# Two attentions in front of two mixtures of experts: sums by a column of ones, and the order of z, splits and choice

## The chip, the cores and the metric

One Trainium2 chip, all eight cores. The batch of 128 sequences is split, 16 to a core; no core talks to another. The metric is the time of the slowest core in microseconds (us).

## The reference

Two layers, each a gated cross attention and a gated mixture of experts, all in float32. x is (128, 64, 128), the context as well.

```python
x = x + tanh(g_xattn[0]) * attention_0(layernorm(x), ctx)     # 16 heads of 8, softmax over 64 keys, q/k/v with biases
x = x + tanh(g_ffn[0]) * experts_0(layernorm(x))              # 32 experts of width 64 and a shared one; 4 of 8 groups, then top 8
x = x + tanh(g_xattn[1]) * attention_1(layernorm(x), ctx)     # 16 heads of 64, mask on keys, output matrix and bias
x = x + tanh(g_ffn[1]) * experts_1(layernorm(x))              # 8 experts of width 512, top 2, exact gelu

attn = softmax(q @ k.T / sqrt(8));  out = attn @ v            # attention_0, per head
```

The router of experts_0 takes the sigmoid of 32 logits, sums groups of four, keeps four groups, takes the eight largest scores and divides them by their sum. The router of experts_1 takes the two largest of eight logits and the softmax of the two.

## The kernel before

Each core has 1024 tokens: 8 tiles of 128 (two sequences of 64 in a tile), 4 pairs of tiles, 2 groups of four tiles. The engines' programs are written out by hand, with a semaphore for each hand-over; each engine works through its own list in order. The four stages are blocks with a barrier after each: attention_0 (pair by pair), experts_0 and experts_1 (group by group, TensorE full), attention_1 (pair by pair).

**attention_0.** TensorE turns z (the normalized x), projects q and k into `early` and `late`, and makes scores per tile (L717). VectorE takes the maximum over 64 keys (L522) and subtracts it (L526), ScalarE takes the exponential (L626), VectorE sums it and takes the reciprocal (`denominators`, L532, L534), GpSimd multiplies (`normalize`, L463). TensorE turns the result (`turn`, L727), ScalarE copies it out of PSUM (L619), TensorE weighs the values (L741: 8 products with weights of 128 by 32 in `vz`, which holds the values of two sequences with zeros between), ScalarE copies (`keep_heads`, L632), and 8 products with a matrix of ones, `place`, bring the heads into the order of x (`output`, L751). A pair's probabilities are turned in the iteration of the next pair. Beside this the weights of the later stages are loaded in chunks by SP and split into a rounded part and a remainder (float32 products of large matrices are made from three products of such parts): for experts_0 `weights_high` on ScalarE (L637) and `weights_low` on GpSimd (L468), for attention_1 both parts on GpSimd (`attention_parts`, L480, L482).

At the end of the stage the router of experts_0 chooses for group 0: layer norm of group 0 with a root made from integer operations (`variance`, L67 to L75; `scale`, L92 to L104), z (`normalize`, L114), turned (L145), logits (L162), sigmoid (`score`, L225), and the choice on VectorE (`score_groups` to `over_their_sum`, L230 to L256, with comparisons L182 and L183). Pair 3's update of x is made at the start of experts_0 (L981), ahead of the first down product.

**attention_1.** For each pair: scores (L1331, with the mask L1321), softmax with sums and a normalization on GpSimd (L1110), q, keys and values of the next pair in chunks through three banks (`ORDER`), turned probabilities, weighed values (L1353), high and low part of the result (`output_high` L1245 on ScalarE, `output_low` L1169 on VectorE), and the output product of the last pair (L1362). VectorE copies the values out of PSUM (`keep_values`, L1141). z of pair i + 1 is made and turned between the two scores of pair i. GpSimd splits w1 of experts_1 in eight chunks (`split`, L1124, L1126), 2, 3 and 3 of them after the normalizations of pairs 0, 1 and 2. In pair 3 the router of experts_1 chooses on VectorE; its second half stands behind the update of pair 2.

**experts_1.** 32 steps per group; `combine` (L1585, L1589) adds an expert's result. During group 0, z of group 1 is made, and its low part (L155) follows `combine` at step 13; TensorE makes the logits at step 16.

Of the kernel before, what the change touches and what calls it, by code (L numbers as in the profile page):

```python
# [260 lines left out]
class Front1(Front):  # L261
# [13 lines left out]
    def compare_logits(self, dve, n, bank):  # L275
        dve.wait_ge(self.logits_mm, n + 1)
        dve.tensor_copy(self.logit[:, :, :], bank[:, 0:4 * E1].rearrange("p (t e) -> p t e", t=4)).then_inc(self.read_logits, 1)
        dve.drain()
        self.compare(dve, self.logit[:, :, :])
# [90 lines left out]

def attention_0(nc, s, a):
# [4 lines left out]
    with ExitStack() as ctx:  # L376
# [9 lines left out]
        qk_in, v_in = sb("qk_in", [P, 2 * D + 6]), sb("v_in", [P, 5 * D])  # L386
        wq, wk, bq, bk, head_mask = [qk_in[:, at:at + n] for at, n in ((0, D), (D, D), (2 * D, 1), (2 * D + 1, 1), (2 * D + 2, 4))]
        wv, place = v_in[:, 0:D], v_in[:, D:5 * D].rearrange("p (b h g r d) -> p b h g r d", b=2, h=2, r=2, d=8)
        bv, bq_masked = sb("bv", [P, D]), sb("bq_masked", [P, 4])
        z, zT = sb("z", [P, 2, D]), sb("zT", [P, 2 * P])  # L390
        qm, kz = sb("qm", [P, 4, 4, S]), sb("kz", [P, 4, 4, S])
        vz = sb("vz", [P, 2, 2, 8, 2, 16])
        top, den, rden = sb("top", [P, 2, 16]), sb("den", [P, 2, 16]), sb("rden", [P, 2, 16])
        below_top = sb("below_top", [P, 2, 8 * P])
        probs, probsT = sb("probs", [P, 2, 8 * P]), sb("probsT", [P, 2, 8 * P])
        heads = sb("heads", [P, 2, 2, 2, S])
# [10 lines left out]
        loaded, loaded_too, rest_loaded, gates_loaded = sem("loaded"), sem("loaded_too"), sem("rest_loaded"), sem("gates_loaded")  # L407
# [3 lines left out]
        k_mm, qk_mm, qk_ready, v_mm, v_ready = sem("k_mm"), sem("qk_mm"), sem("qk_ready"), sem("v_mm"), sem("v_ready")  # L411
        scores_mm, shifted, exped = sem("scores_mm"), sem("shifted"), sem("exped")
        den_ready, normed = sem("den_ready"), sem("normed")
        pT_mm, pT_ready = sem("pT_mm"), sem("pT_ready")
        heads_mm, heads_ready, y_mm, x_new = sem("heads_mm"), sem("heads_ready"), sem("y_mm"), sem("x_new")
# [4 lines left out]
        front = scores[:, 0, 0, :, :, :].rearrange("p g b j -> p (g b j)")  # L420
# [6 lines left out]
        then = [(s.ctxT[:, q_rows:], a["ctxT"][:, q_rows:]), (v_in[:, :], a["v_in"]), (bv[:, :], a["bv0"].partition_broadcast(P))]  # L427
# [3 lines left out]

        def keys_of(k):

            return early[:, 2 * P:4 * P] if k else late[:, 0:2 * P]

        @block.sync
        def _(sp):
            sp.dma_start(s.x[:, 0:2, :], a["x"][:, 0:2, :]).then_inc(x_in[0], 16)
            for dst, src in first_on_sync:
                sp.dma_start(dst, src).then_inc(loaded, 16)  # L440
            sp.dma_start(s.x[:, 2:NT, :], a["x"][:, 2:NT, :]).then_inc(x_in[1], 16)
            for dst, src in then:
                sp.dma_start(dst, src).then_inc(loaded_too, 16)
            for k in range(2):
                sp.dma_start(attn_staging[:, k, :], a["w_attn"][:, k * 1024:(k + 1) * 1024]).then_inc(attn_loaded[k], 16)
            for dst, src in rest:
                sp.dma_start(dst, src).then_inc(rest_loaded, 16)
            for k in range(2):
                sp.dma_start(staging[:, k, :], a["w_moe0"][:, k * CHUNK0:(k + 1) * CHUNK0]).then_inc(w_loaded[k], 16)
            for k in range(2, 4):  # L450
                sp.wait_ge(attn_split, k - 1)
                sp.dma_start(attn_staging[:, k % 2, :], a["w_attn"][:, k * 1024:(k + 1) * 1024]).then_inc(attn_loaded[k % 2], 16)
            for k in range(2, 5):
                sp.wait_ge(w_split, k - 1)
                sp.dma_start(staging[:, k % 2, :], a["w_moe0"][:, k * CHUNK0:(k + 1) * CHUNK0]).then_inc(w_loaded[k % 2], 16)

        @block.gpsimd
        def _(pool):
            def normalize(i):
                for t in range(2):  # L460
                    pool.wait_ge(den_ready, 2 * i + t + 1)
                    p = probs[:, t, :].rearrange("p (g j) -> p g j", j=S)
                    pool.tensor_tensor(p, p, rden[:, t, :].unsqueeze(2).broadcast_to([P, HEADS, S]), ALU.mult).then_inc(normed, 1)  # L463

# [28 lines left out]
            pool.memset(kz[:, :, :, :], 0.0)  # L493
# [16 lines left out]
        def _(dve):  # L510
# [51 lines left out]
            for i in range(N):  # L562
# [4 lines left out]
                if i > 0:  # L567
                    values(i - 1)
# [1185 lines left out]
```

## Time and profile before

| | us |
|---|---|
| time, median of 3 runs | 387.12 (386.07 to 387.59) |
| time of the profiled execution | 388.21 |
| its span, slowest core (core 3) | 386.3 |
| spans of the eight cores | 378.8 to 386.3 |
| mean granted TensorE clock of the cores | 0.925 to 0.948 |
| busy: TensorE, VectorE, ScalarE, GpSimd | 327.3, 285.5, 214.5, 141.7 |
| chain that ended last: share of TensorE | 18% of the span, all of it after 284 us |

The span is the time from the first to the last instruction of a core. "Busy" counts the instructions' own time, and an operation that is held up after its start counts as busy. "Idle before" is how long the engine stood before an instruction, and behind the arrow who released it. A float32 product appears as two records. A granted clock of 1 is 2.4 GHz, 0.5 is 1.2 GHz.

### The profile page before, as it was taken

To read this page: it belongs to the slowest core of one execution; us is meant where nothing else is said; L and a number is where in the kernel's file an instruction comes from. 1 tells how busy PE (TensorE), PEld (TensorE's weight loads), DVE (VectorE), ACT (ScalarE), POOL (GpSimd) and SP (SyncE) were. 2 spreads that over 40 slices of the span, in tenths; PEclk is the share of its full clock that TensorE was granted. 3 is DMA by queue.
4 is the path that set the end of the run, shared out by engine and by line. 5 is a ranking of instruction groups with operands and counts; after the bars stand their busy time and mean duration, and the time that the engine had idled before them with its cause. 6 is when DMAs were issued, how large, how long until landed. Compare 5 with 4: busy or idle time off the path is not lost. (4 is left out here: it accounts for less than half of the span.)

```text
span 386.3 us, 7104 instructions; the slowest of 8 cores (378.8 to 386.3 us)
## 1 busy us (share of the span) xinstructions
PE 327.3 (85%) x2682; PEld 262.5 (68%) x2682; DVE 285.5 (74%) x569; ACT 214.5 (56%) x364; POOL 141.7 (37%) x107
## 2 busy tenths in 40 slices
PE   0658987649999999999996998949599899999994
PEld 0447765437786777687774977837488677888883
DVE  2587768887958758744898758898728869777776
ACT  1676775624574543554570653713647667877770
POOL 3477874541544654542093466852200000000000
PEclk9978989588999999999996998968879989999998
DMA  4830412000000000001103012200007000420000
GB/s 121 221 136 7 127 61 68 2 1 3 0 0 3 0 1 2 0 1 61 50 7 105 2 58 67 78 24 0 2 3 218 2 0 1 162 59 28 2 0 27
DMA packets 7569, 16.50 MB, mean 43 GB/s; under 512 B 2016, under 2 KB 2656, under 8 KB 7536
## 3 DMA queue, kind: packets, MB, share of 16 engines
q1 hardware_dynamic: 5952, 11.80, 10.3%
q0 software_dynamic: 1152, 4.19, 3.4%
q8 instruction: 21, 0.34, 0.4%
q10 hardware_dynamic: 432, 0.07, 0.1%
q14 instruction: 12, 0.10, 0.1%
HBM read 15.50 MB, written 0.56 MB: 42 GB/s over the span
## 5 line engine op out<-in xcount | busy, mean ns | idle before, releaser
L915 POOL TENSOR_TENSOR e_hidden_lo<-e_hidden,e_hidden_hi 128x512 fp32r<-128x512 f32 x32 | 41.6, 1301 | 52.7 <-ACT e_hidden_hi L928 52.4
L1548 ACT ACTIVATE e_active<-e_up,b_sb 128x512 f32<-128x512 f32 x64 | 44.1, 693 | 21.3 <-PE e_up L1513 19.3
L1579 DVE TENSOR_TENSOR e_hidden_lo<-e_active,e_hidden_hi 128x512 fp32r<-128x512 f32 x64 | 43.7, 691 | 16.3 <-ACT e_hidden_hi L1539 14.7
L993 DVE TENSOR_TENSOR e_raised<-e_up,e_gated 128x512 f32<-128x512 f32 (+1 forms) x34 | 23.4, 689 | 22.0 <-PE e_up L843 16.6
L938 ACT ACTIVATE e_gated<-e_gate 128x512 f32<-128x512 f32 (+1 forms) x34 | 20.2, 595 | 24.6 <-PE e_gate L843 24.5
L928 ACT ACTIVATE e_hidden_hi<-e_hidden 128x512 fp32r<-128x512 f32 x34 | 21.3, 629 | 19.4 <-DVE e_hidden L975 19.2
L1539 ACT ACTIVATE e_hidden_hi<-e_active 128x512 fp32r<-128x512 f32 x48 | 30.1, 626 | 0.0
L1110 POOL TENSOR_TENSOR a_probs<-a_probs,a_rden 128x512 f32<-128x512 f32 x16 | 16.4, 1048 | 32.0 <-DVE a_rden L1164 32.0
L1511 PE MATMUL e_up<-zT_hi,w_hi 128*128 128x512 f32 x64 | 25.9, 405 | 0.3 <-PEq L1060 0.3
L1512 PE MATMUL e_up<-zT_lo,w_hi 128*128 128x512 f32 x64 | 25.8, 403 | 0.0
L1513 PE MATMUL e_up<-zT_hi,w_lo 128*128 128x512 f32 x64 | 25.7, 402 | 0.0
L717 PE MATMUL a_scores<-a_kz,a_qm 128*128 128x256 f32 x64 | 20.5, 477 | 3.2 <-ACT a_qm L612 3.2
L1261 ACT ACTIVATE a_probs<-a_probs 128x1024 f32<-128x1024 f32 x8 | 8.5, 1061 | 24.0 <-DVE a_probs L1157 24.0
L975 DVE TENSOR_TENSOR e_hidden<-e_spread,e_raised 128x512 f32<-128x512 f32 x32 | 21.8, 680 | 0.0
L463 POOL TENSOR_TENSOR a_probs<-a_probs,a_rden 128x1024 f32<-128x1024 f32 x8 | 15.2, 1902 | 17.2 <-DVE a_rden L534 17.2
L1141 DVE COPY a_values<-a_work 128x512 f32<-128x512 f32 x16 | 10.7, 681 | 11.4 <-PE a_work L1311 11.3
L717 PEld LDWEIGHTS a_scores<-a_kz,a_qm 128*128 128x128 f32 x64 | 14.6, 239 | 6.4 <-ACT a_qm L612 3.9
L841 PE MATMUL e_gate<-zT_hi,w_hi 128*128 128x512 f32 (+1 forms) x34 | 14.4, 422 | 4.6 <-PEq L376 4.6
L1126 POOL TENSOR_TENSOR w_lo<-a_staging,w_hi 128x1024 fp32r<-128x1024 f32 x6 | 14.2, 2371 | 8.4 <-issue 8.4
L468 POOL TENSOR_TENSOR w_lo<-a_staging,w_hi 128x1280 fp32r<-128x1280 f32 x5 | 14.6, 2935 | 0.0
L1331 PEld LDWEIGHTS a_scores<-a_keys,fa_q 64*64 64x64 f32 x512 | 11.6, 182 | 4.3 <-issue 4.3
L1511 PEld LDWEIGHTS e_up<-zT_hi,w_hi 128*128 128x128 f32 x64 | 12.1, 190 | 3.6 <-issue 0.6
(259 smaller groups left out, 993.3 us busy)
## 6 DMA issues: line engine op xcount, KB each, us to landing
a_staging<-in_w_moe POOLq DMA_DIRECT2D x8, 512.0 KB, 3.9
e_spread<-f_rows SPq DMA_DIRECT2D x16, 256.0 KB, 6.5
a_staging<-in_w_moe SPq DMA_DIRECT2D x5, 640.0 KB, 6.6
fa_q<-in_w_attn SPq DMA_DIRECT2D x4, 512.0 KB, 7.3
out<-x_sb SPq DMA_DIRECT2D x2, 256.0 KB, 2.0
x_sb<-in_x SPq DMA_DIRECT2D x1, 384.0 KB, 8.2
ctxT_sb<-in_ctxT SPq DMA_DIRECT2D x1, 384.0 KB, 8.2
a_v_in<-in_v_in SPq DMA_DIRECT2D x1, 320.0 KB, 8.8
```

What stands on the lines that cost most here:

```text
L717: last = pe.matmul(scores[:, t, half, :, b, :], q, kz[:, 2 * t + b, :, :], start=True, stop=True)
L915: pool.tensor_tensor(hidden_lo[:, g % RING, :], hidden[:, g % RING, :], hidden_hi[:, g % RING, :].bitcast(F32), ALU.subtract).then_inc(hid ...
L928: act.activation(hidden_hi[:, g % RING, :], hidden[:, g % RING, :], ACT.Copy, bias=0.0).then_inc(hidden_hi_ready, 1)
L938: act.activation(gated[0:m, g % 2, :], gate[0:m, g % 2, :], ACT.Silu, bias=0.0).then_inc(gated_ready, 1)
L975: dve.tensor_tensor(hidden[:, g % RING, :], spread[:, j % 2, :], raised[:, g % 2, :], ALU.mult).then_inc(hidden_ready, 1)
L993: dve.tensor_tensor(raised[0:m, g % 2, :], up[0:m, g % 2, :], gated[0:m, g % 2, :], ALU.mult).then_inc(raised_ready, 1)
L1511: pe.matmul(up[:, q % 4, :], w_hi, z_hi, start=True, stop=False)
L1512: pe.matmul(up[:, q % 4, :], w_hi, z_lo, start=False, stop=False)
L1513: pe.matmul(up[:, q % 4, :], w_lo, z_hi, start=False, stop=True).then_inc(up_mm, 1)
L1539: act.activation(hidden_hi[:, g % RING, :], active[:, g % 4, :], ACT.Copy, bias=0.0).then_inc(hi_ready, 1)
L1548: act.activation(active[:, q % 4, :], up[:, q % 4, :], ACT.Gelu, bias=s.b1[:, q:q + 1]).then_inc(active_ready, 1)
L1579: dve.tensor_tensor(lo, active[:, g % 4, :], hi.bitcast(F32), ALU.subtract).then_inc(lo_ready, 1)
```

## The change

attention_0: the values get a ninth column of ones per head (`values_and_one`), so weighing gives the sum of the exponentials as well; weighing takes the turned probabilities as weights, 64 by 64, and moves nine columns: 32 products per tile, which land in the order of x in `late`. Sums, reciprocals and normalization of probabilities, `keep_heads`, `place` and `output` are gone. The new class `Weighted` divides by the ninth column in the update of x. The loop goes by tiles: the scores of the next tile are made before a tile is turned. `qm` and `kz` are double, the loads are reordered, and GpSimd's splits no longer stand between normalizations. In experts_0 the last pair's update uses `Weighted`.

attention_1: z of pairs 2 and 3 is made and turned a pair earlier, for pair 2 at the end of iteration 0, for pair 3 in iteration 1; z of the experts at the end of iteration 2. Values 0 and 1 of each next pair and the late ones of the last are copied by ScalarE. GpSimd splits one chunk ahead of everything, and holds chunk 1 and chunk 6 back until VectorE has finished a layer norm (`chained`). The router's choice is finished before the update. experts_1: the low part of z goes ahead of `combine`.

```diff
+class Weighted:
+    def __init__(self, nc, s, ctx):
+        self.s = s
+        self.sums = s.late[:, 0:2 * 9 * HEADS].rearrange("p (t h d) -> p t h d", t=2, d=9)
...
+    def add(self, dve, k):
+        dve.reciprocal(self.over[:, :, :, :], self.sums[:, :, :, 8:9])
+        dve.drain()
+        return dve.tensor_tensor(self.mean[:, :, :, :], self.sums[:, :, :, 0:8],
+                                 self.over[:, :, :, :].broadcast_to([P, 2, HEADS, 8]), ALU.mult)
+
+    def into_x(self, dve, k):
+        xt = self.s.x[:, 2 * k:2 * k + 2, :]
+        dve.drain()
+        dve.scalar_tensor_tensor(out=xt, in0=self.mean[:, :, :, :].rearrange("p t h d -> p t (h d)"),
+                                 scalar=self.s.gates[:, 0:1], in1=xt, op0=ALU.mult, op1=ALU.add)
...
@@ attention_0, SP @@
+            for dst, src in values_in:
+                sp.dma_start(dst, src).then_inc(wv_loaded, 16)
             sp.dma_start(s.x[:, 2:NT, :], a["x"][:, 2:NT, :]).then_inc(x_in[1], 16)
             for dst, src in then:
                 sp.dma_start(dst, src).then_inc(loaded_too, 16)
+            sp.dma_start(staging[:, 0, :], a["w_moe0"][:, 0:CHUNK0]).then_inc(w_loaded[0], 16)
+            for dst, src in rest:
+                sp.dma_start(dst, src).then_inc(rest_loaded, 16)
+            sp.dma_start(staging[:, 1, :], a["w_moe0"][:, CHUNK0:2 * CHUNK0]).then_inc(w_loaded[1], 16)
...
+                if k < 4:
+                    sp.wait_ge(attn_split, k - 1)
+                    sp.dma_start(attn_staging[:, k % 2, :], a["w_attn"][:, k * 1024:(k + 1) * 1024]).then_inc(attn_loaded[k % 2], 16)
@@ attention_0, GpSimd @@
+            weights_low(0)
+            weights_low(1)
             attention_parts(0)
-            for i in range(N):
-                normalize(i)
-                weights_low(i)
-                if i < N - 1:
-                    attention_parts(i + 1)
-            weights_low(N)
+            weights_low(2)
+            attention_parts(1)
+            weights_low(3)
+            attention_parts(2)
+            weights_low(4)
+            attention_parts(3)
@@ attention_0, VectorE @@
+            softmax_shift(0)
+            dve.wait_ge(wv_loaded, 16 * len(values_in))
+            values(0)
+            normalize_pair(2)
+            for tile in range(TILES):
+                i = tile // 2
+                if tile % 2 == 0 and i > 0:
+                    update(i - 1)
+                if tile + 1 < TILES:
+                    softmax_shift(tile + 1)
+                if tile % 2 == 0 and i + 1 < N:
+                    values(i + 1)
+                if tile == 1:
+                    normalize_pair(3)
+                if tile == 4:
                     s.ln.variance(dve, 0, 4)
                     s.ln.scale(dve, 0, 4)
                     f0.normalize(dve, 0)
+                if tile == 5:
+                    f0.low_part(dve, 0, front)
@@ attention_0, ScalarE @@
+            normalized_transposed(1)
+            exponential(0)
+            queries(1)
+            keys(1)
+            weights_high(0)
+            for tile in range(TILES):
+                i = tile // 2
+                keep_turned(tile)
+                if tile % 2 and i + 2 < N:
+                    queries(i + 2)
+                if tile == 5:
+                    f0.high_part(act, 0, front)
+                if tile + 1 < TILES:
+                    exponential(tile + 1)
+                if tile % 2 and i + 2 < N:
+                    keys(i + 2)
+                if tile in (0, 2, 4, 5):
+                    weights_high((0, 2, 4, 5).index(tile) + 1)
+                if tile % 2 == 0 and i + 2 < N:
+                    normalized_transposed(i + 2)
+                if tile == TILES - 2:
+                    f0.score(act, 0, front)
+                    act.activation(s.scratch[:, :], s.scratch[:, :], ACT.Silu, bias=0.0)
@@ attention_0, TensorE: weighing and the loop @@
                 for half in range(2):
+                    for g in range(4):
+                        for r in range(2):
+                            head, at = 4 * g + 2 * half + r, (4 * half + g) * P + r * S
+                            for b in range(2):
+                                rows = slice(S * b, S * b + S)
+                                last = pe.matmul(late[rows, 9 * (HEADS * t + head):9 * (HEADS * t + head) + 9],
+                                                 probsT[rows, t, at:at + S], values_and_one[rows, i % 2, t, head, :],
+                                                 start=True, stop=True)
...
+            for tile in range(TILES):
+                i = tile // 2
+                if tile + 1 < TILES:
+                    score(tile + 1)
+                turn(tile)
+                if tile % 2 == 0 and i + 1 < N:
+                    project_v(i + 1)
+                if tile % 2 and i + 2 < N:
+                    project_qk(i + 2)
+                if tile == 5:
+                    pe.wait_ge(v_ready, N)
+                    f0.turn_z(pe, 0, front)
+                if tile == 6:
+                    pe.wait_ge(rest_loaded, 16 * len(rest))
+                    f0.logits(pe, 0, front)
+                weigh_values(tile)
+                if tile % 2 == 0 and i + 2 < N:
+                    turn_z(i + 2)
@@ experts_0, VectorE @@
-            dve.scalar_tensor_tensor(out=xt, in0=attended.rearrange("p (t c) -> p t c", t=2), scalar=s.gates[:, 0:1], in1=xt,
-                                     op0=ALU.mult, op1=ALU.add).then_inc(attended_added, 1)
+            s.weighted.add(dve, PAIRS - 1).then_inc(attended_added, 1)
+            s.weighted.into_x(dve, PAIRS - 1)
@@ attention_1, GpSimd @@
+                if k == 1:
+                    pool.wait_ge(chained, 1)
                 if k == 6:
+                    pool.wait_ge(chained, 2)
                     pool.wait_ge(fa.q_mm, 4 * N)
...
-            for i in range(N):
-                normalize(i)
-                for k in ((0, 1), (2, 3, 4), (5, 6, 7), ())[i]:
+            for i in range(-1, N):
+                if i >= 0:
+                    normalize(i)
+                for k in ((0,), (1, 2), (3, 4, 5), (6, 7), ())[i + 1]:
@@ attention_1, VectorE @@
                     s.ln.scale(dve, 4, 4)
+                    dve.drain().then_inc(chained, 1)
                 if last:
+                    f1.copy_logits(dve, 0, for_experts)
+                    f1.compare_logits(dve)
+                    f1.count_before(dve)
+                    f1.choose_two(dve)
                 if i > 0:
                     update(i - 1)
...
                     s.ln.scale(dve, 0, 4)
+                    dve.drain().then_inc(chained, 1)
+                if i == 1:
+                    fa.normalize(dve, 3)
+                if i == 1:
+                    fa.low_part(dve, 3, turned)
...
+                    if i == 0:
+                        fa.normalize(dve, 2)
...
+                    if i == N - 2:
+                        f1.normalize(dve, 0)
@@ attention_1, ScalarE @@
+                if not last:
+                    keep_values(i + 1, 0)
+                    keep_values(i + 1, 1)
                 output_high(i, 1)
@@ attention_1, TensorE @@
                 if last:
+                    f1.logits(pe, 0, for_experts)
...
+                if i == 1:
+                    pe.wait_ge(x_new, 1)
+                    fa.turn_z(pe, 3, turned)
...
                 weigh_values(i, 1)
+                if i == 0:
+                    pe.wait_ge(experts_added, 1)
+                    fa.turn_z(pe, 2, turned)
@@ experts_1, VectorE @@
                     low(g)
+                    if g == 13:
+                        f1.low_part(dve, 1, turned[:, :])
                     if g % 4 == 1 and g > 8:
                         combine(g // 4 - 2)
```

## Rows read from the trace of the kernel before

**Rows 1.** Busy time by stage: length, busy us of each engine (instructions), granted clock, DMA share

```profile
0.00:86.80 86.80, 54.66 (x437) 42.67 (x437) 61.96 (x131) 49.14 (x84) 51.88 (x35) 0.88 0.29 83
...
178.90:284.50 105.60, 88.44 (x1442) 75.96 (x1442) 80.47 (x136) 48.10 (x80) 48.20 (x40) 0.87 0.13 42
```

**Rows 2.** Timeline of TensorE, first attention: start us, us from first to last, what, idle before

```profile
26.89 3.62 PE L717 MATMUL a_scores<-a_kz,a_qm 128*128 128x256 f32 x8
...
39.80 1.89 PE L717 MATMUL a_scores<-a_kz,a_qm 128*128 128x256 f32 x8
...
41.62 0.65 PE L741 MATMUL late<-a_probsT,a_vz 128*32 128x128 f32 x16
...
42.20 1.09 PE L727 MATMUL a_turned<-ident_sb,a_probs 128*128 128x128 f32 x8
...
43.44 0.97 PE L751 MATMUL late<-a_v_in,a_heads 128*64 128x64 f32 x16
...
52.10 3.43 PE L717 MATMUL a_scores<-a_kz,a_qm 128*128 128x256 f32 x8
...
86.79 0.77 PE L841 MATMUL e_gate<-zT_hi,w_hi 128*128 128x512 f32 x1 [4.62 <-PEq L376]
```

**Rows 3.** Timeline of ScalarE, first attention

```profile
12.60 1.94 ACT L612 ACTIVATE a_qm<-a_early,a_bq_masked,a_qk_in 128x256 f32<-128x256 f32 x4
...
21.00 1.06 ACT L626 ACTIVATE a_probs<-a_below_top 128x1024 f32<-128x1024 f32 x1 [2.03 <-DVE a_below_top L526]
...
26.64 1.28 ACT L637 ACTIVATE w_hi<-a_staging 128x1280 fp32r<-128x1280 f32 x1
...
40.03 1.09 ACT L619 ACTIVATE a_probsT<-a_turned 128x512 f32<-128x512 f32 x2
```

**Rows 4.** Timeline of VectorE, first attention

```profile
42.47 1.23 DVE L522 TENSOR_REDUCE a_top<-a_scores 128x16 f32<-128x1024 f32 x1
...
65.31 0.16 DVE L92 TENSOR_SCALAR ln_rstd<-ln_var 128x4 int32<-128x4 int32 x1
...
67.94 1.11 DVE L114 TENSOR_SCALAR z<-x_sb,ln_mean,ln_rstd 128x128 f32<-128x128 f32 x4
...
75.37 3.07 DVE L182 TENSOR_TENSOR larger<-f_groups 128x256 f32<-128x256 f32 x1
...
81.55 0.43 DVE L189 TENSOR_TENSOR equal<-equal,tri_sb 128x256 f32<-128x256 f32 x1
...
86.13 0.29 DVE L256 TENSOR_TENSOR f_masked<-f_masked,f_total 128x128 f32<-128x128 f32 x1 [0.38 <-issue]
```

**Rows 5.** Timeline of GpSimd, end of the first attention

```profile
75.27 5.92 POOL L468 TENSOR_TENSOR w_lo<-a_staging,w_hi 128x1280 fp32r<-128x1280 f32 x2
```

**Rows 6.** Timeline of TensorE, second attention: small products

```profile
198.03 1.16 PE L1353 MATMUL a_scores<-a_pT,a_values 64*64 64x64 f32 x64
...
268.16 0.96 PE L162 MATMUL a_work<-f_router,zT 128*128 128x8 f32 x8
```

**Rows 7.** Timeline of VectorE, second attention: the layer norm

```profile
195.45 0.95 DVE L67 TENSOR_TENSOR ln_mean<-ln_stats 128x4 f32<-128x4 f32 x1
...
198.86 2.23 DVE L92 TENSOR_SCALAR ln_rstd<-ln_var 128x4 int32<-128x4 int32 x1
```

**Rows 8.** Timeline of TensorE, second attention and second experts: waits

```profile
205.52 0.50 PE L1309 MATMUL a_work<-attn_hi,cT_hi 128*128 128x512 f32 x1 [2.75 <-DVE a_values L1141]
...
233.07 0.55 PE L343 MATMUL late<-ident_sb,fa_z 128*128 128x128 f32 x2 [1.78 <-DVE fa_z L114]
...
255.29 1.19 PE L1321 MATMUL a_scores<-mask_add,pick 128*128 128x512 f32 x2 [4.03 <-DVE a_o_lo L1169]
...
278.94 0.55 PE L1362 MATMUL late<-a_o_hi,attn_hi 128*128 128x256 f32 x1 [2.29 <-DVE a_o_lo L1169]
...
307.09 1.06 PE L162 MATMUL late<-f_router,zT 128*128 128x8 f32 x8 [1.60 <-DVE zT_lo L155]
...
308.75 0.63 PE L1513 MATMUL e_up<-zT_hi,w_lo 128*128 128x512 f32 x1
```

More of the change, by code:

```diff
@@ L419, in attention_0 @@
         f0 = s.f0
-        front = scores[:, 0, 0, :, :, :].rearrange("p g b j -> p (g b j)")
+        front = early[:, :]
         attn_staging = s.fa.q[:, :, :].rearrange("p (u c) t -> p u (c t)", u=2)
@@ L430, in attention_0, with values_of @@
                 (s.b_out[:, :], a["bo1"]), (mask_rows[:, :], a["mask"])]
+        TILES = 2 * N
         def keys_of(k):
             return early[:, 2 * P:4 * P] if k else late[:, 0:2 * P]
+        def values_of(k):
+            return early[:, 0:2 * P] if k else late[:, 2 * P:4 * P]
         @block.sync
@@ L512, in values @@
                 dve.wait_ge(v_mm, k + 1)
-                for b in range(2):
-                    rows = slice(64 * b, 64 * b + 64)
-                    v = early[rows, 0:2 * P].rearrange("p (t a c) -> p t a c", t=2, c=16)
-                    bias = bv[rows, :].rearrange("p (a c) -> p a c", c=16).unsqueeze(1).broadcast_to([64, 2, 8, 16])
-                    last = dve.tensor_tensor(vz[rows, k % 2, :, :, b, :], v, bias, ALU.add)
-                last.then_inc(v_ready, 1)
-            def softmax_top(i, t):
-                dve.wait_ge(scores_mm, 2 * i + t + 1)
-                dve.tensor_reduce(top[:, t, :], scores[:, t, :, :, :, :].rearrange("p h g b j -> p (h g b) j"), X, ALU.max)
+                v = values_of(k).rearrange("p (t h d) -> p t h d", t=2, d=8)
@@ L523, in softmax_top, with softmax_shift @@
+                bias = bv[:, :].rearrange("p (h d) -> p h d", d=8).unsqueeze(1).broadcast_to([P, 2, HEADS, 8])
+                dve.tensor_tensor(values_and_one[:, k % 2, :, :, 0:8], v, bias, ALU.add).then_inc(v_ready, 1)
+            def softmax_shift(tile):
+                t = tile % 2
+                above = scores[:, t, :, :, :, :].rearrange("p h g b j -> p (h g b) j")
+                dve.wait_ge(scores_mm, tile + 1)
+                dve.tensor_reduce(top[:, t, :], above, X, ALU.max)
                 dve.drain()
[L525 to L527 removed]
+                if tile > 1:
+                    dve.wait_ge(exped, tile - 1)
+                dve.tensor_tensor(below_top[:, t, :].rearrange("p (g j) -> p g j", j=S), above,
@@ L541, in update @@
+                s.weighted.into_x(dve, k)
                 dve.drain()
@@ L735, in weigh_values @@
                     if i > 0:
[L736 removed]
+                        pe.wait_ge(y_read, i)
+                pe.wait_ge(pT_ready, 2 * tile + 2)
                 for half in range(2):
[L738 to L752 removed]
+                    for g in range(4):
[6 more added lines that the diff above has]
+                                                 start=True, stop=True)
                 last.then_inc(y_mm, 1)
@@ L1273, in _ @@
                         keep_keys(i + 1, c)
+                if i == 1:
+                    fa.high_part(act, 3, turned)
+                if last:
+                    for c in range(V_LATE, 4):
+                        keep_values(i, c)
                 for t in range(2):
```

303 lines of the change are left out of this document (87 added, 216 removed).

## The prediction

> **What bounds the kernel now.** I read the cores first: all eight lie between 378.8 and 386.3 us, the profiled one is the slowest, so the sum is made on it. Then the busy time by stage. The kernel has four stages with a barrier between them: first attention to 86.8 us, first experts to 178.9, second attention to 284.5, second experts to the end. In the first attention TensorE is busy 54.7 of 86.8 us, in the second 88.4 of 105.6 at a mean clock share of 0.87 [rows 1]; the experts are full of TensorE. What can be saved lies in the two attentions.
>
> The timeline of TensorE in the first attention shows three parts. The first scores of pair 1 start at 26.89, of pair 2 at 39.80, of pair 3 at 52.10: a period of 12.6 us. TensorE's own work in it, read from the starts at full clock (2.4 GHz), is per tile 1.8 for scores, 0.6 for weighing, 0.95 for the turn, 0.9 for the output [rows 2], and by my estimate 2.0 per pair for projections and z, whose operands are of like size: 10.5 of 12.6. From 52.10 to the next stage at 86.79 are 34.7 us, nearly three periods for one pair of scores, half a pair of backlog and the router's choice. There VectorE ends last: its comparisons at 75.37 and 78.37 take 3.07 and about as much again, where the next operation of that shape takes 0.43, and exactly there GpSimd runs two weight splits from 75.27 to 81.19 [rows 4, 5]. So operations that read only SBUF wait while GpSimd works. Without that the choice (75.37 to 86.42) would last 11.05 - 2 x 2.65 = 5.7 us.
>
> In the second attention the same collision appears in the layer norm: one addition of four columns takes 0.95, a shift 2.23 [rows 7], while the whole root needs 2.63 where nothing collides (65.31 to 67.94) [rows 4]. TensorE's waits for VectorE are 2.75, 1.78, 4.03 and 2.29 us [rows 8]. A clock share of 0.87 over 105.6 us is 27 us at the lower level (1.2 GHz), which can cost up to half of itself, 13.7 us.
>
> **First attention, the loop.** VectorE loses, per tile, the sum (a reduction like the 1.23 one [rows 4]) and a small reciprocal; GpSimd loses its normalization; VectorE gains per pair a reciprocal of 32 columns and a product over 256 (0.2 to 0.5 each, between the smallest root step and the 0.43 of the row with 256). It is then at about 8 us per pair and bounds nothing. TensorE loses 0.6 + 0.9 per tile and gets 32 small products, 64 records: weights 64x64, nine columns moving, on two of the array's four quarters. No row shows this form. From below: the weighing of the second attention, 64 records on four quarters in 1.16 us to the end of the last, 17 ns from one to the next. From above: a load of 128 columns with only eight moving: eight in 0.96, some 112 ns each, so half the width 56 ns, 3.6 us per tile if none overlap [rows 6]. I take 28 ns, 1.8 us per tile, since two quarters can overlap: 0.3 us more than what goes.
> The Trainium skill (TensorEngine Tiling, Performance Considerations) counts some 60 cycles for every matmul and advises against tiling where the dimension is small already. By it the 64 records would take 1.6 us at 2.4 GHz; the row of 17 ns is below that rule, and the sum by it would be 8 x 0.2 = 1.6 us lower.
> The period: scores, turn, projection, weighing 1.8 + 0.95 + 1.1 + 1.8 = 5.65, then scores, turn, a wait of 1.4 for keys and copies on ScalarE (its order is queries, exponential, keys, copies: 1.94 + 1.06 + 1.9 + 1.1 [rows 3], keys taken as dear as queries), weighing 1.8, z 0.35: 6.3; with gaps 12.15. Over two periods that is 0.9 less.
>
> **Its start** gets longer. Before, ScalarE did the first exponential at 21.00. Now it is followed by queries 1.9, keys 1.9 and the high part 1.28 before it copies turned probabilities (27.1, to 28.2) [rows 3]; weighing of tile 0 and the turn of z come before the next scores, at 28.2 + 2 to 4 (the clock was low here) = 31.6 against 26.89: +4.7. So pair 3 starts its scores at 31.6 + 24.3 = 55.9, 3.8 late. The reordered loads are hidden: x of the later pairs has two small loads more in front of it, but its root waits for ScalarE anyway, which is at queries until 14.5 [rows 3]; a longer delay would show one for one at the second z. On SP's queue the later chunks now wait for the splits of both kinds in turn; each is used one or two tiles after its buffer comes free, about a landing time and more.
>
> **Its end.** From 55.9: scores and a turn to 58.4. TensorE then waits for the router's z. On VectorE norm, root and z (some 1.0, 2.63, 1.11) come after the shift of tile 5 (53.9) and values; uncovered they end at 59.1. But GpSimd's two last but one splits now fall on them, about 6.5 us of work by the 2.96 of one [rows 5] and a smaller one, and I expect z at 63 (59.1 to 65 are the bounds). Then z, weighing, scores of tile 7 to 67.4, its shift 70.6 (after the update, 1.9), exponential 71.7, sigmoid with its table 73.5, the choice 5.7 without collision, 79.2; with one operation of GpSimd still in the way and the barrier 80.5. The last copies and weighing of tile 7 lie beside the choice. Before: 86.8. **Term: -6.3**, bounds -11 (z at 59, records at 17 ns) and +6 (loads in series, first rival). In the next stage the last pair's update has two more operations before its first down product: +0.4.
>
> **Second attention.** Work moved: values 0 and 1 of each pair from VectorE to ScalarE, which has room (48 of 105.6 us) [rows 1]; z made one pair ahead; splits of GpSimd held until the norm is done. Each hold queues the later splits, the loads issued after them and the next normalization behind it on GpSimd. Terms:
> - the wait of 2.75 for the values' copy shrinks to 1.3, as VectorE is free some 3 us earlier and then z of pair 2 comes first: -1.5, and the scores behind it -1.1
> - 1.78 for z of pair 3 disappears, being made a pair early: -1.8
> - 4.03 for low parts behind a blocked norm: -4.0; its successor is z for the experts, made just before, during the held splits: +1.8
> - the choice no longer stands between the last weighing and its low parts, while GpSimd still paces the last turns and the 2.29 before the output stay: -1.0
> - the lower clock, in my reading, follows such waits; with three of them gone or short I take back 5.4 of the 13.7.
> **Term: -13.0**, bounds -4 (splits late, clock not better) and -19.
>
> **Second experts.** The low part of z moves before a combination of two operations. TensorE waited 1.60 for it, and the products behind it took 0.63 at the lower clock [rows 8]. -1.4, and -1.1 for the clock. **Term: -2.5**, bounds 0 and -3.3.
>
> **Sum.** -6.3 + 0.4 - 13.0 - 2.5 = -21.4 on a profiled execution of 388.2 us (span 386.3, 1.9 around it). The median of the runs is 387.1: 387.1 - 21.4 = 365.7, forecast 366.
>
> **Rivals.**
> - Weight loads do not overlap: 56 ns per record, 8 x 1.8 = 14.4 us more in the first attention, less 2 hidden behind ScalarE: 378. For it: 112 ns for the wide load. Against: 17 ns in the second attention [rows 6]. The Trainium skill (TensorE: Matmul & The Clock Gate, LDWEIGHTS) gives a load its columns over 1.2 per ns, 53 ns here, which would be this case if nothing overlapped.
> - The held splits are late: GpSimd waits for VectorE as VectorE for it, so a split can take twice its work, and now three stand before pair 2's normalization. The turns wait there and the last split runs to the end of the stage; second attention gains 4 instead of 13: 375.
> - The other side: TensorE drops to its lower clock in the loop of the first attention, because nine-column products keep it little at work. Its work of 2 x (1.8 + 0.95 + 1.8) + 2.0 = 11.1 per pair at full clock doubles: 22.2 against 12.15, four pairs 40, less some 7 of slow time already in it: 366 + 33 = 399, slower. It decides from about 2.6 pairs at the lower level. For it: pair 3's scores already fell to it at 52.10 (3.43 instead of 1.89) [rows 2]. Against: its busy share rises.
> - Nothing collides: z at 59, no wait in the second attention, clock full: 353.
> - The choice is not shortened because attention ends later than I think, so that part of the change does nothing: inside the forecast's own range, 359 to 372.
>
> **Chances.** Forecast 0.66, serial loads 0.12, late splits 0.12, low clock 0.04, no collision 0.06. The range leaves out the low clock, half of the fastest case and the outermost of the serial one: 355 to 379. A difference under 0.5% (2 us) can't be told here from none. Faster 0.93, same 0.02, slower 0.05.
>
> **What would show it.** First attention ending near 80 with 64 small records in about 1.8 us per tile (1.1 or 3.6 shows the bounds); pair 3's first scores near 56; comparisons of 0.4 us in the choice; the norms of the second attention in under 4 us and its end 13 us sooner; no 1.6 wait before the router's second product. The prediction fails if the start loses more than 5 us, if GpSimd's splits only collide elsewhere, or if the clock gets worse.

## The result, and the profile after

The changed kernel takes 377.25 us (median of 4 runs, 376.22 to 378.25) against 387.25 for the kernel before: a ratio of 0.9753, 95% interval 0.9728 to 0.9777. It is faster, as forecast, but by 10 us where 21.4 were forecast (366; range 355 to 379).

Where they went is read from the stages. The table takes, on each of the eight cores, the start of the stage's first product and gives the median over the cores (us):

| | first attention ends | first experts | second attention | second experts |
|---|---|---|---|---|
| before | 84.9 | 93.0 | 103.6 | 101.2 |
| after | 87.5 | 92.9 | 94.7 | 97.7 |
| difference | +2.7 | 0.0 | -9.0 | -3.4 |
| forecast | -6.3 | +0.4 | -13.0 | -2.5 |

So two terms missed: the first attention by 9 us, with the wrong sign, and the second by 4. The forecast was worked out on core 3 of the kernel before, whose first attention ended at 86.8, 1.9 later than the median core. Against the profiled core after, which ended it at 87.5, the first miss is 7 us and not 9. The same stages on the profiled core (core 2; columns: length, busy us of each engine with its instructions, granted clock, share and rate of DMA), the counterpart of [rows 1]:

```profile
0.00:87.50 87.50, 62.39 (x692) 53.23 (x692) 52.47 (x116) 45.97 (x76) 36.81 (x27) 0.83 0.27 79
87.50:180.50 93.00, 90.10 (x390) 68.81 (x391) 66.34 (x156) 47.20 (x82) 41.62 (x32) 0.97 0.00 1
180.50:277.40 96.90, 83.45 (x1442) 72.25 (x1443) 73.45 (x128) 51.90 (x89) 48.63 (x40) 0.95 0.15 45
```

In the first attention TensorE is busy 62 us in place of 55 and its granted clock falls from 0.88 to 0.83. In the second the clock rises from 0.87 to 0.95.

**First attention.** TensorE's timeline, start and duration in us, against [rows 2]:

```profile
31.70 3.35 PE L727 MATMUL a_scores<-a_kz,a_qm 128*128 128x256 f32 x8
...
42.72 2.04 PE L754 MATMUL late<-a_values_and_one,a_probsT 64*64 64x9 f32 x64 [0.49 <-ACT a_probsT L636]
...
45.03 3.51 PE L727 MATMUL a_scores<-a_kz,a_qm 128*128 128x256 f32 x8
...
58.18 3.47 PE L727 MATMUL a_scores<-a_kz,a_qm 128*128 128x256 f32 x8
61.44 1.29 PE L738 MATMUL a_turned<-ident_sb,a_probs 128*128 128x128 f32 x8
67.54 1.09 PE L145 MATMUL a_early<-ident_sb,z 128*128 128x128 f32 x4 [4.81 <-DVE z L114]
68.56 3.59 PE L754 MATMUL late<-a_values_and_one,a_probsT 64*64 64x9 f32 x64
72.07 3.72 PE L727 MATMUL a_scores<-a_kz,a_qm 128*128 128x256 f32 x8
...
83.62 3.59 PE L754 MATMUL late<-a_values_and_one,a_probsT 64*64 64x9 f32 x64 [2.96 <-ACT a_probsT L636]
87.54 0.76 PE L832 MATMUL e_gate<-zT_hi,w_hi 128*128 128x512 f32 x1 [0.33 <-PEq L400]
```

Pair 1 starts at 31.70, where 31.6 was forecast. The 64 nine-column records take 2.04 us to the end of the last at full clock (the next work starts 1.97 later: 31 ns from one to the next) and 3.6 at the low one. Then come the losses: the scores at 45.03 and 58.18 run at the low clock, and TensorE waits 4.81 us for the router's z, after which weighing and scores take 3.6 and 3.7 in place of 2.0. Why z is late stands in the timelines of VectorE and GpSimd:

```profile
59.18 2.85 DVE L104 SCALAR_TENSOR_TENSOR ln_rstd<-ln_step,ln_rstd 128x4 f32<-128x4 f32 x1
62.10 0.90 DVE L100 SCALAR_TENSOR_TENSOR ln_step<-ln_rstd 128x4 f32<-128x4 f32 x1
63.08 0.16 DVE L102 TENSOR_TENSOR ln_step<-ln_step,ln_var 128x4 f32<-128x4 f32 x1
63.32 2.17 DVE L104 SCALAR_TENSOR_TENSOR ln_rstd<-ln_step,ln_rstd 128x4 f32<-128x4 f32 x1
...
66.28 1.12 DVE L114 TENSOR_SCALAR z<-x_sb,ln_mean,ln_rstd 128x128 f32<-128x128 f32 x4
...
81.14 0.28 DVE L230 TENSOR_REDUCE f_groups<-f_scored 128x32 f32<-128x128 f32 x1 [2.77 <-ACT f_scored L225]
81.50 0.43 DVE L182 TENSOR_TENSOR larger<-f_groups 128x256 f32<-128x256 f32 x1
```

```profile
59.12 2.88 POOL L493 TENSOR_TENSOR w_lo<-a_staging,w_hi 128x1280 fp32r<-128x1280 f32 x1 [7.13 <-ACT w_hi L648]
61.95 1.04 POOL L505 CAST attn_hi<-fa_q 128x1024 fp32r<-128x1024 f32 x1
63.13 2.34 POOL L507 TENSOR_TENSOR attn_lo<-fa_q,attn_hi 128x1024 fp32r<-128x1024 f32 x1
```

Three operations on four columns, 0.16 us each when alone, take 2.85, 0.90 and 2.17: each began while a split was running and ended with it. That is 5.4 us of holding. The collision with the choice, on the other hand, is gone: its comparison takes 0.43 where it took 3.07 [rows 4]. The stage ends with two things almost at once: the choice at 86.88 and the last weighing at 87.21.
The Trainium skill (SBUF — State Buffer, SBUF: two separate sides) says that whichever of GpSimd's operation and a VectorE operation with two SBUF inputs comes first keeps the shared ports for the whole instruction. The rows above agree (2.85 beside a split of 2.88).

**Second attention.** On VectorE, and what GpSimd does meanwhile (against [rows 7, 8]):

```profile
237.31 3.98 DVE L67 TENSOR_TENSOR ln_mean<-ln_stats 128x4 f32<-128x4 f32 x1
...
247.66 4.78 DVE L114 TENSOR_SCALAR z<-x_sb,ln_mean,ln_rstd 128x128 f32<-128x128 f32 x4
```

```profile
237.22 4.04 POOL L1102 TENSOR_TENSOR a_probs<-a_probs,a_rden 128x512 f32<-128x512 f32 x4
245.20 1.04 POOL L1119 CAST attn_hi<-a_staging 128x1024 fp32r<-128x1024 f32 x1 [3.94 <-DVEq L1199]
246.46 2.38 POOL L1121 TENSOR_TENSOR attn_lo<-a_staging,attn_hi 128x1024 fp32r<-128x1024 f32 x1 [0.22 <-issue]
248.79 1.03 POOL L1119 CAST attn_hi<-a_staging 128x1024 fp32r<-128x1024 f32 x1
249.98 2.38 POOL L1121 TENSOR_TENSOR attn_lo<-a_staging,attn_hi 128x1024 fp32r<-128x1024 f32 x1 [0.16 <-issue]
```

The last splits were held until the statistics were done, and start exactly then, at 245.20; z of the experts comes behind four low parts and runs into them (4.78 for 1.1 of work). TensorE's longest waits in this stage (us in total, times, longest):

```profile
PE a_work L145 <- DVE z L114: 4.1, 1, 4.1
PE a_scores L1357 <- POOL a_probs L1102: 2.4, 6, 0.5
PE late L1378 <- DVE a_o_lo L1166: 2.1, 1, 2.1
PE a_scores L1337 <- DVE a_o_lo L1166: 1.5, 3, 0.9
```

The 2.75 for the values of [rows 8] is gone. Of the 4.03 for low parts three short waits of 1.5 in all are left, and 0.5 of the 1.78 for z of the next pair. The wait for z of the experts has grown: in the kernel before the same product waited 1.2 us,

```profile
PE a_work L145 <- DVE z L114: 1.2, 1, 1.2
```

and now it waits 4.1. On the profiled cores TensorE stood idle 17.2 us of this stage before and 13.4 after, and its busy time fell by 5.0 (88.44 to 83.45, the same number of records).

### The profile page after: what moved, and what is told of

Its sections match the earlier page's. It is cut to its first block and busy times, and to the rows that moved or that the text cites. A ratio compares the mean times of both kernels' runs of the same rounds, so it can differ in the third digit from the quotient of the medians.

```text
span 375.1 us, 7599 instructions; the slowest of 8 cores (370.1 to 375.1 us)
## 1 busy us (share of the span) xinstructions
PE 328.6 (88%) x2938; PEld 269.0 (72%) x2938; DVE 269.7 (72%) x549; ACT 214.9 (57%) x364; POOL 127.1 (34%) x99
## 5 line engine op out<-in xcount | busy, mean ns | idle before, releaser
L1564 ACT ACTIVATE e_active<-e_up,b_sb 128x512 f32<-128x512 f32 x64 | 43.9, 690 | 17.2 <-PE e_up L1529 14.8
L727 PE MATMUL a_scores<-a_kz,a_qm 128*128 128x256 f32 x64 | 23.7, 536 | 3.2 <-ACT a_qm L626 3.2
L754 PE MATMUL late<-a_values_and_one,a_probsT 64*64 64x9 f32 x512 | 20.9, 220 | 5.8 <-ACT a_probsT L636 5.7
L754 PEld LDWEIGHTS late<-a_values_and_one,a_probsT 64*64 64x64 f32 x512 | 20.3, 167 | 7.6 <-ACT a_probsT L636 3.9
L493 POOL TENSOR_TENSOR w_lo<-a_staging,w_hi 128x1280 fp32r<-128x1280 f32 x5 | 14.4, 2889 | 31.8 <-ACT w_hi L648 31.8
L727 PEld LDWEIGHTS a_scores<-a_kz,a_qm 128*128 128x128 f32 x64 | 16.8, 274 | 7.1 <-ACT a_qm L626 3.9
L548 DVE TENSOR_REDUCE a_top<-a_scores 128x16 f32<-128x1024 f32 x8 | 9.7, 1217 | 14.3 <-PE a_scores L727 14.3
L636 ACT ACTIVATE a_probsT<-a_turned 128x512 f32<-128x512 f32 x16 | 8.6, 591 | 14.1 <-PE a_turned L738 14.0
```

The lines of the kernel that those rows point to most:

```text
L727: last = pe.matmul(scores[:, t, half, :, b, :], q, kz[:, i % 2, 2 * t + b, :, :], start=True, stop=True)
L754: last = pe.matmul(late[rows, 9 * (HEADS * t + head):9 * (HEADS * t + head) + 9], probsT[rows, t, at:at + S], values_and_one[rows, i % 2, ...
L1564: act.activation(active[:, q % 4, :], up[:, q % 4, :], ACT.Gelu, bias=s.b1[:, q:q + 1]).then_inc(active_ready, 1)
```

## The experiments

All ratios are to the kernel before on the same chip, with 95% intervals; stage lengths are medians over the eight cores, as above.

**old_first.** The changed kernel with `attention_0`, the handover in `experts_0` and the weights' layout of the kernel before.

> The changed kernel with the first attention of the kernel before (and its handover to the first experts); second attention and second experts as changed. Theory (the trace after: the first attention ends at 87.5 us in place of 86.8, the first experts take 0.9 us more, all the gain is behind 180 us): 375.7 us, 1.5 below the changed kernel's 377.3. Rival (the new first attention does give the six microseconds that were forecast, and the stages behind it lose them): about 383.5.

Measured: 374.8 us, 0.9675 (0.9648 to 0.9702). The stages: 84.8, 92.7, 95.2, 98.0. The new first attention made the kernel slower by 0.8%; all the gain is behind it. The rival is out.

**z_first.** What collides with the router's z is held.

```diff
             attention_parts(1)
+            pool.wait_ge(z_made, 1)
             weights_low(3)
...
                     f0.normalize(dve, 0)
+                    dve.drain().then_inc(z_made, 1)
```

> GpSimd's fourth low part and third attention split of the first attention wait until the router's z is made. Theory (collision): the normalisation that ran from 57.2 to 67.4 us ends at about 62.9, TensorE's wait of 4.8 us for it falls under 1, the clock does not fall there, so that the weighing and the scores behind it take 2.0 us each in place of 3.6 and 3.7: the stage ends 5 to 7 us earlier, 371.5 in all. Rival A (the small products bring the clock down by themselves): the wait goes but the cold spell stays, 374. Rival B (the router's choice ends the stage by the sigmoid, whatever z does): 377.

Measured: 372.8 us, 0.9613 (0.9582 to 0.9644), by the ratios 5.4 us below the changed kernel; the first attention ends at 80.1, 7.4 earlier. TensorE on the profiled core (core 5), no wait before z, and full clock behind it:

```profile
63.43 0.60 PE L145 MATMUL a_early<-ident_sb,z 128*128 128x128 f32 x4
64.39 2.04 PE L757 MATMUL late<-a_values_and_one,a_probsT 64*64 64x9 f32 x64 [0.36 <-ACT a_probsT L639]
66.36 1.99 PE L730 MATMUL a_scores<-a_kz,a_qm 128*128 128x256 f32 x8
```

The collision theory holds, size included: TensorE's wait of 4.8 us for z is gone, and so are the 3.3 us by which low clock had stretched the weighing and the scores behind it. Rival A holds on two of the eight cores at most: between 64 and 68 us six were granted the full clock, cores 3 and 6 a mean of 0.70 and 0.59. Of the 7.4 us the first experts give 1.0 back (94.0 for 92.9; TensorE waits 2.4 us in all for `e_hidden` there on core 5, where it waited 1.4). A split still falls on the update of pair 2, as in the changed kernel (2.23 us there, 0.48 when free; VectorE, core 5):

```profile
67.44 2.48 DVE L391 SCALAR_TENSOR_TENSOR x_sb<-weighted_mean,gates_sb,x_sb 128x256 f32<-128x256 f32 x1
```

**z_second.** The second signal that GpSimd's splits 6 and 7 wait for moves from behind the statistics to behind z.

```diff
                     s.ln.scale(dve, 0, 4)
-                    dve.drain().then_inc(chained, 1)
...
                     if i == N - 2:
                         f1.normalize(dve, 0)
+                        dve.drain().then_inc(chained, 1)
```

> The last two splits of the second attention wait for z of the experts itself in place of the statistics ahead of it. Theory (the held z is the loss): z takes 1.1 us in place of 4.8, TensorE's wait of 4.1 us for it falls to about 0.5 and the clock does not fall behind it: 373 to 373.5. Rival (the splits only move on to the last pair's softmax and hold VectorE there): the wait goes and the same time is lost at the last pair's reductions, 376.5 to 377.5.

Measured: 371.8 us, 0.9609 (0.9583 to 0.9634); the second attention lasts 90.2, 4.5 less. VectorE, GpSimd and TensorE's wait for z on core 7:

```profile
247.91 1.11 DVE L114 TENSOR_SCALAR z<-x_sb,ln_mean,ln_rstd 128x128 f32<-128x128 f32 x4
249.22 1.23 DVE L1152 TENSOR_REDUCE a_top<-a_scores 128x16 f32<-128x1024 f32 x1 [0.20 <-issue]
250.52 1.23 DVE L1154 TENSOR_TENSOR a_probs<-a_scores,a_top 128x1024 f32<-128x1024 f32 x1
```

```profile
250.39 2.39 POOL L1121 TENSOR_TENSOR attn_lo<-a_staging,attn_hi 128x1024 fp32r<-128x1024 f32 x1 [0.22 <-issue]
252.72 1.04 POOL L1119 CAST attn_hi<-a_staging 128x1024 fp32r<-128x1024 f32 x1
253.91 2.38 POOL L1121 TENSOR_TENSOR attn_lo<-a_staging,attn_hi 128x1024 fp32r<-128x1024 f32 x1 [0.16 <-issue]
```

```profile
PE a_work L145 <- DVE z L114: 0.6, 1, 0.6
```

z takes 1.11 us and TensorE waits 0.6 for it, as expected. The rival fell: the moved splits lie beside the softmax, whose operations read the scores in PSUM, and these keep their 1.23 us.

**wide.** Sixteen columns moved per head in place of nine.

```diff
-        values_and_one = sb("values_and_one", [P, 2, 2, HEADS, 9])
+        values_and_one = sb("values_and_one", [P, 2, 2, HEADS, 16])
```

The sums in PSUM get a stride of 16 as well, and the ones fill columns 8 to 15.

> The weighing of the first attention moves sixteen columns for each head in place of nine (seven more columns of ones, nothing reads their sums). Theory (the narrow products leave TensorE so little used that its clock falls around them): the falls at 44.9 and 58.5 us go, each pair is 1.6 us shorter, 374 to 374.5. Rival (a record of the weighing is set by its 64x64 weights, and the clock by something else): records stay at 31 ns and the time at 377. Third (the price goes by columns): records of 45 to 55 ns, 8 tiles by 64 records by 18 ns, 386 at the most.

Measured: 376.9 us, 0.9736 (0.9710 to 0.9762), the same as the changed kernel. The records take as long, and on the profiled core (core 5) the clock falls where it did:

```profile
50.13 2.04 PE L754 MATMUL late<-a_values_and_one,a_probsT 64*64 64x16 f32 x64
...
58.11 3.67 PE L727 MATMUL a_scores<-a_kz,a_qm 128*128 128x256 f32 x8
```

Seven more columns are free: the number of columns is not the price. The clock falls with sixteen columns too, so the narrow width alone is not what lowers it. Whether the width matters to how often it falls is not shown. Worked out from the granted clock between 40 and 64 us, the eight cores spent 3.4 to 8.2 us at the low clock in the changed kernel (median 6.7) and 0 to 7.2 here (median 3.8), in one execution each.

**twice.** Each nine-column product is issued two times.

```diff
-                            for b in range(2):
+                            for b in (0, 1, 0, 1):
```

> The changed kernel with each nine-column product of the first attention issued twice (the same sum is written again). Theory (in the changed first attention TensorE itself sets the period of a pair, 11.6 us of products and the low clock's extra 1.6 of some 13.2): 2.04 us more for each of 8 tiles at the full clock, 3.6 at the lower: 394 to 399. Rival (another engine sets the period and the products lie beside it): under 385.

Measured: 399.5 us, 1.032 (1.027 to 1.037). 128 records take 3.90 us at full clock, 1.86 more than 64, and 7.0 at the low one. The stage ends at 102 to 111 us (median 108.0, 20.5 later): 8 x 1.86 = 15, and low clock accounts for the rest as far as the cores show it. Core 1, with 3.4 us of low clock between 40 and 64 us, ends at 102, and core 0, with 14.4, at 111. The full price is paid, so TensorE sets the pace of the changed first attention.

**both.** The edits of z_first and z_second together.

> Both holds together: the first attention's fourth split waits for the router's z, the second attention's last two splits for z of the experts. Theory (two separate losses, each at its own place): the two single gains add, 5 of the one and 5.3 of the other below the changed kernel's 377.3: 367. Rival (they share a gain, such as one spell of the lower clock or the first experts' ready weights): 369.5 or more.

Measured: 366.7 us, 0.9477 (0.9439 to 0.9516). Stages 80.4, 94.1, 90.0, 97.7. By the ratios the single gains were 5.4 and 5.6 us, and together they are 10.7: the two losses are separate and add up. This is the fastest kernel of the study, 2.8% under the changed one.

**tail.** On top of both, the sigmoid ahead of the last exponential.

```diff
+                if tile == TILES - 2:
+                    f0.score(act, 0, front)
                 if tile + 1 < TILES:
                     exponential(tile + 1)
...
                 if tile == TILES - 2:
-                    f0.score(act, 0, front)
```

> As the kernel with both holds, and ScalarE makes the router's sigmoid before the last tile's exponential in the first attention (the logits are done 2.9 us ahead of that exponential, and ScalarE sits idle). Theory: the choice begins 2.8 us earlier, the last exponential stays where it is since its table load falls into the idle time, the last weighing starts about 1 us earlier: 364.5 to 365. Rival (the last tile's weighing, not the choice, decides when the first experts begin): 366.5.

Measured: 366.95 us, 0.9489 (0.9456 to 0.9523): nothing. The choice did begin 0.56 us after the softmax in place of 2.77, but now under GpSimd's last split, and the last exponential got a table load of 1.28 us ahead of it (core 2):

```profile
73.92 0.29 DVE L230 TENSOR_REDUCE f_groups<-f_scored 128x32 f32<-128x128 f32 x1 [0.56 <-ACT f_scored L225]
74.29 2.60 DVE L182 TENSOR_TENSOR larger<-f_groups 128x256 f32<-128x256 f32 x1
```

There the choice ended at 81.85; the last weighing ran to 82.6 and set the end, as the rival had it.

**low_alone.** The kernel before with one edit of the change.

```diff
                     low(g)
+                    if g == 13:
+                        f1.low_part(dve, 1, turned[:, :])
                     if g % 4 == 1 and g > 8:
                         combine(g // 4 - 2)
...
-                        if q == 13:
-                            f1.low_part(dve, 1, turned[:, :])
```

> The kernel before, with one edit of the change alone: in the second experts the second group's low part is made ahead of the combining of step 13. Theory (TensorE's wait of 1.6 us for it goes, and the spell of the lower clock behind it): 1.4 to 4.1 us below the kernel before, of which the forecast took 2.5. Rival (the clock falls there anyway, or the combining is late next): within 1 us of the kernel before.

Measured: 383.8 us, 0.9924 (0.9901 to 0.9947), which is 2.9 us; the second experts last 98.3 in place of 101.2. The changed kernel has 97.7 there; no run shows where the other 0.6 comes from. The wait of 1.60 is down to this, on core 4:

```profile
PE late L162 <- DVE zT_lo L155: 0.2, 1, 0.2
```

**no_hold.** The changed kernel without its first hold in the second attention.

```diff
-                if k == 1:
-                    pool.wait_ge(chained, 1)
```

> The changed kernel without the first hold of the second attention: GpSimd's second split doesn't wait for the statistics that end at 202 us. Theory (the hold earns its keep as the forecast had it): three of the small operations and z are held 2 to 3 us again, TensorE's wait for z of pair 2 grows from 0.5 to about 3 us: 379 to 380. Rival (z of pair 2 is asked for late enough since it is turned behind the weighing): 377 to 377.5.

Measured: 383.4 us, 0.9912 (0.9888 to 0.9936); the second attention takes 101.3, 6.6 more, where 2 to 3 were expected. The statistics of pair 0 and TensorE's waits on core 2:

```profile
199.41 1.01 DVE L69 TENSOR_TENSOR ln_var<-ln_stats 128x4 f32<-128x4 f32 x1
200.49 0.91 DVE L71 TENSOR_SCALAR ln_mean<-ln_mean 128x4 f32<-128x4 f32 x1
...
201.62 2.40 DVE L75 SCALAR_TENSOR_TENSOR ln_var<-ln_rstd,ln_var 128x4 f32<-128x4 f32 x1
```

```profile
PE a_work L145 <- DVE z L114: 4.1, 1, 4.1
PE late L345 <- DVE fa_z L114: 3.9, 1, 3.9
PE late L1376 <- DVE a_o_lo L1164: 3.2, 1, 3.2
```

One wait in the code is worth 6 us: 3.4 of it is the wait for z of pair 2 (3.9 for 0.5), and 1.1 the longer last wait (3.2 for 2.1). The rest goes with a lower granted clock in this stage, 0.92 for 0.95.

**best_first.** More collisions of the first attention taken away, on top of both.

```diff
-                if tile in (0, 2, 4, 5):
-                    weights_high((0, 2, 4, 5).index(tile) + 1)
+                for k in {0: (1,), 2: (2, 3), 5: (4,)}.get(tile, ()):
+                    weights_high(k)
...
             attention_parts(1)
-            pool.wait_ge(z_made, 1)
             weights_low(3)
             attention_parts(2)
+            pool.wait_ge(z_made, 1)
             weights_low(4)
```

with `z_made` given behind the update of pair 2, no longer behind z, and Silu's table loaded last. So the hold of z_first is moved and not kept.

> As the kernel with both holds; in the first attention ScalarE makes the fourth high part at tile 2, so that GpSimd's fourth low part and third attention split lie before the statistics of z; its last two splits wait for the update of pair 2; and ScalarE loads Silu's table behind the last turned tile. Theory (collisions at the update, 1.8 us, and the table load ahead of the last tile, 1 to 2 us, still set the start of the first experts at about 80.4 us): 2 to 3.5 us less, 364. Rival (the splits now fall on the start of the statistics and on the choice and hold them there): 366 to 368.

Measured: 367.25 us, 0.9490 (0.9467 to 0.9513), the first attention ends at 82.2: no gain. Whether it is a loss of 1.8 there can't be said, since best_all with the same first attention ends it at 80.8. On core 0 the update of pair 2 is free again (0.48 us), but the moved split held the update of pair 1 (1.92 us for 0.48), and TensorE again waited 2.5 us for z. The rival is right in the number and not in the place: neither the statistics nor the choice was held there. Splits that are moved off one chain of small operations land on another.

**best_all.** On top of best_first, the sixth split behind the third pair's normalization.

```diff
-                for k in ((0,), (1, 2), (3, 4, 5), (6, 7), ())[i + 1]:
+                for k in ((0,), (1, 2), (3, 4), (5, 6, 7), ())[i + 1]:
```

The second hold moves along, from the seventh split to the sixth.

> As the kernel before it in this list, and in the second attention the sixth split moves behind the third pair's normalisation, which can then begin 2.8 us earlier. Theory (the normalisation holds a statistic for 4.0 us, and z of the experts is 0.6 us late to TensorE): 0.5 to 1 us less. Rival (three splits in a row behind z end at 258 us, past the start of the last pair's normalisation at 255.8, which waits for them): 1 to 2.5 us more.

Measured: 373.96 us, 0.9666 (0.9642 to 0.9690); the second attention takes 96.9, 7.1 more. The last pair's normalization waits for three splits, and TensorE for it (core 3):

```profile
PE a_scores L1362 <- POOL a_probs L1106: 7.2, 2, 6.9
```

## Why the prediction missed, step by step

- **First attention, -6.3: wrong sign, +2.7.** The step that failed is "I expect z at 63 (59.1 to 65 are the bounds)". z came at 67.4, outside them. On the profiled core the holding alone was 5.4 us where I had allowed 3.9, and the chain began later, since pair 3 was late. The second part of the same step is the stretch behind z. To the end of the last scores I had 4.4 us at full clock; it took 8.25 (67.54 to 75.79), since the clock was low behind the wait for z. z_first shows both. That it ends the stage at 80.1, beside the forecast 80.5, is luck: the forecast had 3.9 us of holding in it, and without them its own steps give 76.6. Behind the 3.5 us between them stand the late pair 3 (58.18 for 55.9) and the update of pair 2, held by 2.0 us, which the forecast had left out.
- **The start, +4.7: right** (31.70 for 31.6).
- **The period, 12.15: too short.** 13.3 and 13.15 were measured (from 31.70 to 45.03 and 58.18). Each holds one set of scores at the low clock, about 1.5 us more. At full clock it would be 11.7. I had put clock loss in this loop down as a rival at 399, for a loop wholly at the low level; the part that did happen I had left out, though [rows 2] show the scores of pairs 1 and 3 at the low clock (3.62 and 3.43 for 1.89).
- **Small products, 28 ns: right in kind** (31 ns, 1.97 us per tile for 1.8). Neither bound. twice shows that this price is paid in full.
- **The choice, 5.7: right** (81.14 to 86.88), and so is its start 2.8 us after VectorE was free, for the sigmoid behind the last exponential (2.9 in the forecast). That the last weighing lies beside the choice is just missed: with Silu's table ahead of its copy and at the low clock it ended 0.3 us after it.
- **Second attention, -13.0: -9.0.** The waits of 2.75, 1.78 and 4.03 went or shrank about as forecast, and TensorE's busy time fell by 5.0 where 5.4 were taken for the clock. What failed is the term "+1.8" for z of the experts: the wait grew from 1.2 to 4.1 us, with low clock behind it. I had named the held splits as its cause and priced them too low. z_second takes this loss out and gives 13.4 us against the kernel before; that this is near 13.0 is no confirmation of the sum, which without its +1.8 would be -14.8. All waits together gave 3.7 us where the terms without the clock add up to 7.6.
- **Second experts, -2.5: -3.4**; alone, low_alone gives 2.9. Right.
- **First experts, +0.4: 0.0.** Below what the cores' spread can tell.
- **Rivals.** Late splits (375) came nearest by number, but not by its mechanism: TensorE waited only 2.4 us in all for normalized probabilities. That mechanism was seen in best_all alone, with 7.2 us. Serial loads, the whole loop cold and "nothing collides" did not happen. (The bounds of the terms add up to 354 for the last of these, where 353 is written.) The kernel of both comes to 366.7, the forecast's number, but it is another kernel, and this says nothing for the forecast.

Open: what lowers the clock once in most periods. At 44.9 and 58.5 us it fell with TensorE busy but for 0.49 us in that period; the narrow width alone is not the cause (wide), and on three cores of z_first (0, 2 and 5) the granted clock was 1.00 from 40 to 56 us with the same work. No run separates the cause.

## What to carry to other kernels

When an order is rearranged so that a collision of two engines goes from one place, list all chains of small SBUF operations and look where the moved work lands: one collision moved there can cost all that the other gave back, and a wait of TensorE can cost more than itself, where the clock is low behind it (here 4.8 us of wait, 3.3 of slow products). Put the signal that releases background work behind the last operation that someone waits for, here z, and not behind the statistics ahead of it. When TensorE sets a loop's pace, price a term at the clock that such loops were granted in the profile, not at full clock.

## What the runs showed of the hardware that was not expected

- A product with 64x64 weights and 9 columns, and one with 16, take the same 31 ns from one record to the next on two quarters of the array; with 64 columns on four quarters 17 ns were seen [rows 6].
- An operation of VectorE on four columns that begins under a split of GpSimd lasts as long as the split, 2.85 beside 2.88; one that began with four normalizations in a row waited for all of them, 3.98 beside 4.04. Those of the softmax that read PSUM are not held: 1.23 us with and without. Nor is a sum over one input in SBUF: `a_den` took 1.21 us beside a split (z_second, core 7) and 1.21 with GpSimd idle (the changed kernel, core 2).
- ScalarE's change of function costs 1.28 us each time, seen from exponential to sigmoid before L225 and from sigmoid to Silu before L686: these two stood ahead of the last tile's copy, which TensorE waited for (2.96 us at 83.62).
